# Graph layer with a mixture of experts: another order of the transfers and of the first tile's steps, and the first norm and the last store in two parts

### What is the reference?

```python
x = x + gnn(layernorm(x), adj, eps, W1, b1, W2, b2)   # x: 8 x 1024 x 128, adj: 8 x 1024 x 1024, float32
x = x + ffn(layernorm(x), router and expert weights)

def gnn(x, adj, eps, W1, b1, W2, b2):                 # 128 -> 256 -> 128
    aggregated = einsum('bnm,bmd->bnd', adj, x)
    h = (1.0 + eps) * x + aggregated
    h = relu(h @ W1 + b1)
    return h @ W2 + b2

def ffn(f, ...):                                      # E = 6 experts, 128 -> 128 -> 128 -> 128, top 2
    rh = relu(f @ router_w1 + router_b1)
    p = softmax(rh @ router_w2 + router_b2)
    top_w, top_i = top_k(p, 2)
    w = softmax(top_w)
    h1 = relu(einsum('bsd,edh->bseh', f, expert_w1) + expert_b1)
    h2 = relu(einsum('bseh,ehf->bsef', h1, expert_w2) + expert_b2)
    out = einsum('bsef,efo->bseo', h2, expert_w3) + expert_b3
    return sum over the two chosen experts of w * out
```

### What was edited?

Every engine's list of steps is put in another order. SyncE issues x of tile 0 ahead of the second tile's adjacency, and the experts' weights `e1`, `e2` and `e3` later than before. ScalarE issues no expert weights, loads its function table through a small activation ahead of its first wait, and issues its half of tile 2's adjacency after the first tile's hidden layer; it also issues half of tile 3's. The first norm and the last sum and store are made in two parts. TensorE's sum of the biases moves from tile 1's blocks into tile 2's, and four dummy matmuls are added. The loops have the same steps in another order, some of them one round later. The split of the bias terms on VectorE, not shown, is rewritten without two small tiles.

```diff
             def store_y(t):
                 b, h = t // 2, t % 2
                 sp.wait_ge(s_fin, t + 1)
-                sp.dma_start(out[b, h * TN:(h + 1) * TN, :].rearrange("(k p) d -> p k d", p=P), y[:, h]) \
+                k = slice(0, KT // 2 if t == NT - 1 else KT)
+                sp.dma_start(out[b, h * TN:(h + 1) * TN, :].rearrange("(k p) d -> p k d", p=P)[:, k], y[:, h, k]) \
                     .then_inc(s_out[h], 16)
...
                 if t >= 2:
                     sp.wait_ge(s_tp, (t - 1) * MB)
                 if t < F32_TILES:
+                    if t == 1:
+                        load_x(0)
                     for part in range(ROW_PARTS[t]):
                         load_first_rows(sp, t, (2, 3), part)
                 else:
-                    load_adj(sp, t, (2, 3) if t == F32_TILES else range(Q))
+                    load_adj(sp, t, (2, 3) if t < 4 else range(Q))
...
             load_weights()
             load_rw1()
             reload_adj(1)
+            load_x(0)
             load_x_perm(2)
-            load_x(0)
-            load_e3()
+            load_e1(sp)
             load_x_perm(3)
             reload_adj(2)
+            load_e2(sp)
             load_x(1)
-            load_x(2)
+            load_e3()
             load_x_perm(4)
             reload_adj(3)
+            load_x(2)
+            write_gates(0)
+            read_gates(0, 0)
             load_x_perm(5)
-            write_gates(0)
             load_x(3)
-            read_gates(0, 0)
 
             for i in range(0, NT + 2):
                 reload_adj(i + 4)
-                read_gate_parts(i - 1)
                 write_gates(i)
                 load_x_perm(i + 5)
+                read_gate_parts(i - 1)
                 read_gates(i, 0)
                 read_gates(i, 1)
                 store_y(i - 2)
+                load_x(i + 2)
                 read_gates(i, 2)
-                load_x(i + 3)
             for h in range(2):
-                sp.wait_ge(s_out[h], 16 * B)
+                sp.wait_ge(s_out[h], 16 * (B + h))
 
         @block.gpsimd
         def _(pool):
...
-            def rsqrt_first():
-                pool.wait_ge(s_ve_first, 1)
-                flat = "p h m -> p (h m)"
-                nc.gpsimd.tensor_tensor(rstd1[:, :, :].rearrange(flat), ve1[:, :, :].rearrange(flat), half_neg[:, :],
-                                        ALU.pow).then_inc(s_rstd_first, 1)
+            def rsqrt_first(h):
+                pool.wait_ge(s_ve_first, h + 1)
+                nc.gpsimd.tensor_tensor(rstd1[:, h], ve1[:, h], half_neg[:, :], ALU.pow).then_inc(s_rstd_first, 1)
...
+            rsqrt_first(0)
             add_diagonal(0, 0)
-            rsqrt_first()
+            rsqrt_first(1)
             add_diagonal(0, 1)
+            weight_low(0)
...
-            for i in range(0, NT):
+            for i in range(0, NT + 1):
                 adj_low(i + 2, 6)
+                rsqrt2(i + 1)
+                h1_low(i - 1, 4)
                 adj_low(i + 2, 7)
+                adj_low(i + 3, 0)
                 h1_low(i, 0)
-                adj_low(i + 3, 0)
                 adj_low(i + 3, 1)
-                rsqrt1(i + 4)
                 adj_low(i + 3, 2)
                 adj_low(i + 3, 3)
+                adj_low(i + 3, 4)
+                h1_low(i, 2)
+                adj_low(i + 3, 5)
+                rsqrt1(i + 5)
                 add_b2(i + 2)
-                h1_low(i, 2)
-                adj_low(i + 3, 4)
                 add_diagonal(i + 4, 0)
+                xn_low(i + 4)
                 add_diagonal(i + 4, 1)
-                adj_low(i + 3, 5)
-                h1_low(i, 4)
-                xn_low(i + 4)
-                rsqrt2(i + 2)
 
         @block.vector
         def _(dve):
...
-            def first_variance():
-                dve.wait_ge(s_ln1, F32_TILES * LN_STEPS)
-                v_.tensor_scalar(ve1[:, :, :], mv1[:, :, :, 1], LN_EPS, None, ALU.add).then_inc(s_ve_first, 1)
-
-            def norm_first():
-                dve.wait_ge(s_rstd_first, 1)
-                for m in range(MB):
-                    h, k = divmod(m, HB)
-                    one = v_.tensor_scalar(xn_first[:, m, :], x_perm[:, m, :], mv1[:, h, k, 0:1], rstd1[:, h, k:k + 1],
-                                           ALU.subtract, ALU.mult)
-                    if k == HB - 1:
-                        one.then_inc(s_norm_first, 1)
+            def first_variance(h):
+                dve.wait_ge(s_ln1, (h + 1) * LN_STEPS)
+                v_.tensor_scalar(ve1[:, h], mv1[:, h, :, 1], LN_EPS, None, ALU.add).then_inc(s_ve_first, 1)
+
+            def norm_first(h):
+                dve.wait_ge(s_rstd_first, h + 1)
+                for k in range(HB):
+                    m = h * HB + k
+                    last = v_.tensor_scalar(xn_first[:, m, :], x_perm[:, m, :], mv1[:, h, k, 0:1],
+                                            rstd1[:, h, k:k + 1], ALU.subtract, ALU.mult)
+                last.then_inc(s_norm_first, 1)
...
-                TT(y[:, t % 2].rearrange("p k d -> p (k d)"), acc[:, :],
-                   x2[:, t % 4].rearrange("p k d -> p (k d)"), ALU.add).then_inc(s_fin, 1)
+                for part in range(2 if t == NT - 1 else 1):
+                    k = slice(2 * part, 2 * part + 2) if t == NT - 1 else slice(0, KT)
+                    TT(y[:, t % 2, k].rearrange("p k d -> p (k d)"), acc[:, k.start * P:k.stop * P],
+                       x2[:, t % 4, k].rearrange("p k d -> p (k d)"), ALU.add).then_inc(s_fin, 1)
...
             ln1_stats(0)
+            first_variance(0)
             ln1_stats(1)
-            first_variance()
+            first_variance(1)
+            norm_first(0)
             transpose_adj(0, 0)
             transpose_adj(0, 1)
-            norm_first()
+            norm_first(1)
             transpose_adj(0, 2)
             transpose_adj(0, 3)
             transpose_adj(0, 4)
             transpose_adj(0, 5)
             transpose_adj(0, 6)
             transpose_adj(0, 7)
+            h_lo(0)
             transpose_adj(1, 0)
             transpose_adj(1, 1)
-            h_lo(0)
...
             for i in range(0, NT + 1):
                 transpose_adj(i + 3, 0)
+                expert_gate(i - 1, 2)
+                gate_parts(i)
                 transpose_adj(i + 3, 1)
+                turn_gates(i)
+                expert_gate(i - 1, 3)
+                h1_low(i - 1, 5)
                 transpose_adj(i + 3, 2)
                 transpose_adj(i + 3, 3)
                 x_lo(i + 1)
                 expert_gate(i - 1, 4)
                 h_lo(i + 2)
+                transpose_adj(i + 3, 4)
                 expert_gate(i - 1, 5)
                 h1_low(i, 1)
-                transpose_adj(i + 3, 4)
+                transpose_adj(i + 3, 5)
                 ln1_stats(i + 5)
-                transpose_adj(i + 3, 5)
                 less_max(i + 1)
+                transpose_adj(i + 3, 6)
                 expert_gate(i, 0)
-                transpose_adj(i + 3, 6)
                 top_two(i + 1)
+                transpose_adj(i + 3, 7)
                 finish(i - 1)
                 expert_gate(i, 1)
-                transpose_adj(i + 3, 7)
                 h1_low(i, 3)
                 residual(i + 2)
                 ln2_stats(i + 2)
-                expert_gate(i, 2)
-                gate_parts(i + 1)
-                turn_gates(i + 1)
-                expert_gate(i, 3)
-                h1_low(i, 5)
 
         @block.scalar
         def _(act):
             copy = ACT.Copy
+
+            def store_last_half():
+                act.wait_ge(s_fin, NT + 1)
+                k = slice(KT // 2, KT)
+                act.dma_start(out[B - 1, TN:2 * TN, :].rearrange("(k p) d -> p k d", p=P)[:, k], y[:, 1, k]) \
+                    .then_inc(s_out[1], 16)
+
+            def reload_adj_half(t):
+                act.wait_ge(s_tp, (t - 1) * MB)
+                load_adj(act, t, (0, 1))
 
             @split_in_turn
             def adj_high(t, m):
             load_biases(act)
             for part in range(ROW_PARTS[1]):
                 load_first_rows(act, 1, (0, 1), part)
-            load_e1(act)
-            load_e2(act)
-            act.wait_ge(s_tp, MB)
-            load_adj(act, 2, (0, 1))
+            act.wait_ge(s_setup, 3)
+
+            nc.scalar.activation(no_use[:, :], ln_eps[:, :], copy)
+
             weight_high(0)
             h_hi(0)
             h1(0, 0)
             h1(0, 1)
+            reload_adj_half(2)
+            weight_high(1)
+            moments2(0)
+            offset2(0)
+            norm2(0)
             moments1(2)
-            weight_high(1)
             weight_high(2)
+            offset1(2)
+            norm1(2)
+            x_hi(0)
+            moments1(3)
+            xn_high(2)
+            offset1(3)
+            h_hi(1)
+            router_hidden(0)
+            norm1(3)
+            adj_high(2, 0)
+            exp_logits(0)
+            adj_high(2, 1)
```

(183 more changed lines are left out.)

### What did one profiled run look like?

How to read it: one execution, slowest core, us unless ns; L and a number is a source line. 1 busy time by engine, 2 the same in 40 slices (tenths; PEclk the granted TensorE clock), 3 DMA queues, 4 the chain that set the end, 5 groups by cost and what they waited for, 6 DMA issues and landing times.

```text
span 443.2 us, 8031 instructions
## 1 busy us (share of the span) xinstructions
PE 420.5 (95%) x2482; PEld 365.0 (82%) x2482; DVE 349.3 (79%) x1026; ACT 319.2 (72%) x751; POOL 308.5 (70%) x266
## 2 busy tenths in 40 slices
PE   5767979999999999999999999999999999999996
PEld 5656647888888889888888889888888889887886
DVE  5556968989797988889797888898896987656743
ACT  0147977697969789697969789697969786666551
POOL 2137996996997969796997969696987957512221
PEclk9959988999999999999999999999999999999999
DMA  6998969948867596958767686959776342031461
GB/s 212 268 252 177 205 128 230 198 169 184 218 144 179 174 174 186 208 179 186 217 137 159 204 174 183 215 174 211 199 154 148 115 105 93 31 144 37 136 184 39
DMA packets 76199, 74.57 MB, mean 168 GB/s; under 512 B 9544, under 2 KB 69724, under 8 KB 76156
## 3 DMA queue, kind: packets, MB, share of 16 engines
q1 hardware_dynamic: 70674, 69.85, 64.5%
q10 hardware_dynamic: 5482, 4.21, 3.8%
HBM read 69.25 MB, written 4.78 MB: 167 GB/s over the span
## 4 chain that ended last, share of the span: by engine, by line
PE 82%; DMA 5%; SPq 4%; POOL 4%; ACT 2%; DVE 1%; issue 1%; DVEq 0%; ACTq 0%
PE bank L1142 18%; PE bank L1035 17%; PE bank L1037 17%; PE bank L1036 17%; PE bank L1082 6%; DMA e_sb<-L_ffn_expert_w 4%; PE bank L1105 3%; POOL adj_lo L460 2%; SPq L258 2%; PE bank L1089 2%; PE bank L1151 1%; PE bank L1051 1%; DMA gate_all<-gate_rows 1%; SPq L263 1%; POOL h1e_lo L467 1%
## 5 line engine op out<-in xcount | busy, mean ns | idle before, releaser
L460 POOL TENSOR_TENSOR adj_lo<-adjT,adj_hi 128x512 fp32r<-128x512 f32 x112 | 144.4, 1301 | 13.2 <-ACT adj_hi L828 13.1
L467 POOL TENSOR_TENSOR h1e_lo<-h1e,h1e_hi 128x512 fp32r<-128x512 f32 x48 | 66.0, 1375 | 78.8 <-ACT h1e L938 78.8
L1142 PE MATMUL bank<-e_sb,h2e 128*128 128x128 f32 x768 | 99.4, 276 | 0.0
L937 ACT ACTIVATE h1e_hi<-bank,bias_cols 128x512 fp32r<-128x512 f32 x96 | 65.7, 684 | 45.2 <-PE bank L1037 44.8
L1142 PEld LDWEIGHTS bank<-e_sb,h2e 128*128 128x128 f32 x768 | 94.3, 192 | 3.1
L655 DVE SCALAR_TENSOR_TENSOR h2e<-bank,neg_eb,gate_all 128x512 f32<-128x512 f32 x96 | 70.5, 736 | 19.2 <-DMA gate_all<-gate_rows 14.7
L575 DVE STREAM_TRANSPOSE adjT<-raw 128x512 f32<-128x512 f32 x112 | 73.7, 684 | 3.3 <-POOL adj_lo L460 3.3
L828 ACT ACTIVATE adj_hi<-adjT 128x512 fp32r<-128x512 f32 x112 | 68.3, 628 | 0.0
L938 ACT ACTIVATE h1e<-bank,bias_cols 128x512 f32<-128x512 f32 x96 | 65.5, 683 | 0.0
L1035 PE MATMUL bank<-adj_hi,xn_lo 128*128 128x512 f32 x112 | 47.6, 425 | 3.3 <-POOL adj_lo L460 3.2
L1037 PE MATMUL bank<-adj_hi,xn_hi 128*128 128x512 f32 x112 | 44.9, 401 | 0.0
(11 more groups left out here) (119 smaller groups left out, 810.9 us busy)
## 6 DMA issues: line engine op xcount, KB each, us to landing
raw<-adj SPq DMA_DIRECT2D x54, 512.0 KB, 9.1
gate_all<-gate_rows SPq DMA_DIRECT2D x48, 512.0 KB, 5.4
x<-x SPq DMA_DIRECT2D x16, 256.0 KB, 2.8
y_out<-y SPq DMA_DIRECT2D x16, 256.0 KB, 5.7
x_perm<-x SPq DMA_DIRECT2D x60, 64.0 KB, 3.9
raw<-adj ACTq DMA_DIRECT2D x8, 128.0 KB, 5.1
raw<-adj SPq DMA_DIRECT2D x8, 128.0 KB, 5.6
raw<-adj ACTq DMA_DIRECT2D x4, 256.0 KB, 8.2
```

Of the source, the lines that this page charges most:

```text
L460: nc.gpsimd.tensor_tensor(adj_lo[:, n % SLOTS, :], adjT[:, n % RING, :], adj_hi[:, n % SLOTS, :].bitcast(F32), ALU.subtract).then_inc(s_ad ...
L467: nc.gpsimd.tensor_tensor(h1e_lo[:, e % 2, :], h1e[:, e % 2, :], h1e_hi[:, e % 2, :].bitcast(F32), ALU.subtract).then_inc(s_h1lo["pool"], 1)
L937: nc.scalar.activation(h1e_hi[:, e % 2, :], z1[e % 2][:, :], ACT.Relu, bias=eb1_col[:, e:e + 1])
L1142: last = mm(acc[:, n], h2e[:, e % 2, n], e3_sb[:, e, :], start=(e == 0 and k == 0), stop=False, skip_group_check=True)
```

### How long did it take before?

| | before |
|---|---|
| median of 3 runs | 444.09 us (443.94 to 447.23) |
| the profiled execution | 444.97 us, span 443.2 us |
| TensorE busy | 420.5 us (95%) |
| VectorE busy | 349.3 us (79%) |
| ScalarE busy | 319.2 us (72%) |
| GpSimd busy | 308.5 us (70%) |
| transfers | 74.57 MB, mean 168 GB/s |

### What was expected?

The prediction took TensorE as full from 125 to 400 us, with idle time to win only at the two ends. Filling and end came off the start: 444.1 - 5.5 - 1.3 = 437.3 us, range 432 to 443.

### Faster or slower?

Slower: a run takes 3.5% more time than it did.

The changed kernel took 461.48 us (median of 4 runs, 459.06 to 463.24) against 445.66 us before (median of 4; a fourth run of 449.18 us stands beside the three of the table): a ratio of 1.0351, 95% interval 1.0294 to 1.0407. It is slower, by 15.8 us. The profiled execution took 463.24 us, with a span of 461.4 us.

What follows compares the result with a forecast made beforehand.

Steps and rivals of the forecast that it cites:

- has the same work in another order, which passes on most of an earlier start: Filling: GpSimd, whose low part of the adjacency holds TensorE 2.07 us at 61.21, gains little itself.
- First hidden layer to start near 21 us: Filling: early table load and tile 2's issue moved behind the first tile's chain start it earlier than 24.73, about 3.7 us.
- The third expert weights no longer stop tile 1's sums: Filling: the stop until 35.08 leaves this place; the 1.14 us wait goes, the 1.50 us bias product is only moved.
- Tile 2 some 4 us earlier: Filling: about 1.2 MB of expert weights move behind tile 2 or later, worth some 4 us at 252 GB/s.
- 5.5 us for the filling as the sum: Filling: overlapping gains of early start, weights' stop and tile 2's arrival, taken as 5 to 6 us together.
- The reordered loop: Loop, strongest opposing case: GpSimd or VectorE not ready, 15 rounds lose 0.5 us each; about 445 us, 447 with later tile 2.
- 1 to 1.5 us at the end: End: last sum of 0.69 us and its store halved, gates' write ahead of other reads, gaining 1 to 1.5 us.

### Why was the prediction wrong?

The prediction said 437.3 us, range 432 to 443; the kernel took 461.5. There are two causes of the measured outcome, and both act mainly in the filling, the stretch before the loop.

**The main cause is one step in VectorE's new list.** The statistics of tile 4 stand behind tile 1's residual and the split of the bias terms, each of which waits about 1.9 us for TensorE, and ScalarE's list has the step that uses the statistics ahead of expert 2's activations. ScalarE stood 9.5 us, TensorE 7.16 us in one piece. With these statistics alone moved ahead of the residual the kernel took 452.9 us instead of 461.5, 8.6 of the 15.8 us lost. The prediction read waits of the old trace and said what goes from them. It didn't walk the new lists against each other for waits that the old trace can't contain. That is the step that failed: of GpSimd it held that it "has the same work in another order, which passes on most of an earlier start", and for the new order of VectorE and ScalarE in the filling it had no term at all. Each engine ran its list in order here, so a step that nothing near needed held all steps behind it.

**The second cause is where the buffers lie.** The prediction didn't look at the small tiles. The change drops `cT` and `cT_hi` and adds `no_use`, and the adjacency's buffer moved from byte 39424 of each partition to 39392, and everything behind it by the same 32 bytes. With an unused tile of 32 bytes that undoes this, the changed kernel took 456.0 us, 5.5 less, or 3.1 less once the statistics were moved; with the same tile in the kernel before, which moves its buffers off, that took 452.5 us instead of 446.0. The packets of 1024 bytes took 92 ns instead of 81. The Trainium skill, in "DMA: Bandwidth & Descriptors", section "How a descriptor splits into AXI transactions", says of reads that, when a descriptor doesn't start at a multiple of 256 bytes, its first transaction starts at the boundary below and the unused bytes still cost. What moved here is where the transfers write, so it is an inference to carry this over: byte 39424 is a multiple of 256 and 39392 is not, and 1024 bytes would by that rule be cut into 5 transactions instead of 4, an estimate. The packet times agree in direction, 13% and 11% longer (91.9 against 81.1 ns and 89.4 against 80.7), but no run here shows transactions.

Point by point:

- First hidden layer to start near 21 us instead of 24.73: right, 20.76 (a second profile of the kernel before had 26.88). The first tile's second norm was reached 4.4 us earlier (37.35 against 41.71).
- The third expert weights no longer stop tile 1's sums: right, that wait is gone. But its 1.14 us was no fixed amount: in that second profile TensorE didn't wait for them at all.
- Tile 2 some 4 us earlier, since 1.2 MB of weights move behind it (at the 252 GB/s that was used this is nearer 4.7): wrong in sign. Its diagonal came at 49.73 us, against 41.45 and 44.08 in two profiles of the kernel before. Part of that is the single execution: with only tile 4's statistics moved, which touches nothing up to there, it came at 46.09. Most of the rest is the buffers' place: put back, it came at 44.29 us, and the kernel before with its buffers displaced had it at 46.90. GpSimd also stood 3.1 us, until 48.49, for x of tile 1, which was issued behind the second layer's weights; issuing x ahead of them brought the time to 458.4 us, 3.1 less with overlapping intervals, and 0.7 less once the statistics were moved. With the first two layers' weights issued early again it came at 46.35 us, so no run shows a gain from their later place.
- 5.5 us for the filling as the sum: the first tile gained 4 us, then 22 were lost, and the loop's first bias product began 17.6 us late.
- The reordered loop, named as the way to a slower time at 0.5 us a round: didn't happen. Fifteen rounds took 345.2 us against 344.3. The doubt about the new order was right, but it named the wrong place, the loop and not the filling.
- 1 to 1.5 us at the end: 0.3 us. The last sum was indeed 0.42 instead of 0.69 us, but from the start of the last bias product to the end of the span it was 3.5 us after and 3.8 before. The gates' earlier write didn't shorten the last rounds visibly.

With both causes taken out the kernel took 449.8 us, still 3.8 us over the kernel before (ratio 1.0115, 1.0052 to 1.0178). What makes these up isn't shown. In that profile TensorE still stood 4.4 us for the low part of the first tile's x, 3.9 us for expert 0's low part and 2.3 us for the low part of the first expert weights, in a stretch (40 to 60 us) with a clock of 0.60. With the buffers still displaced, moving the weights' split earlier shrank the second of these waits to 1.0 us at most and gained nothing (ratio 1.0165 against 1.0155 without it), so that wait by itself isn't the answer; the others were not tried.

### What carries over to other kernels?

When several engines' lists are put in a new order, read for each moved step what the engines behind it will wait for; the waits of the old trace tell only what can be won. Declarations of small tiles ahead of large buffers are a part of the change: compare the addresses of the transfers' targets in the two compiled programs. And the filling paid twice for a gap here, by the gap and by the lower clock beside it.

### What did the runs show that wasn't expected?

A move of the adjacency's buffer and all behind it by 32 bytes cost 1.5% of the whole kernel before (ratio 1.0152, 1.0087 to 1.0217) with all instructions and transfers the same. It cost this although TensorE bounds the loop: between 100 and 350 us TensorE was busy for 249.4 of 250 us in the shifted kernel and 250 in the other, so most of the loss is in the filling: TensorE's first product of the gates with the expert biases, once a tile, began at 101.8 us there, against 95.1 and 97.0 in the two profiles of the kernel before, and TensorE waited 3.5 us for the third expert weights, against 1.1 and none. From the first to the last of these products it was 345.7 us against 344.3 in both profiles of before.

The clock fell with the gaps: 0.62 and 0.67 in the two stretches of 20 us in which TensorE of the changed kernel was busy for 10.6 and 11.7 us. A matmul of 512 columns started 0.43 us after the last at the low level (61.67 to 62.10) and 0.23 us at full clock (88.38 to 88.61). The Trainium skill, in "TensorE: Matmul & The Clock Gate", section "What's actually happening", says that the throttled state is the default and activity releases it; the traces agree, with the clock at 0.94 from 80 to 100 us, where TensorE was busy for 17.6 of 20 us, and at 1.00 from 100 us on, where it was busy throughout.
